# Three-scale network block: second half of the middle sum moved into the attention's first steps, weight splits of both mixtures moved into the first attention

**Trace summary.** How to read it: one execution, slowest core, us unless ns; L and a number is a source line. 1 busy time by engine, 2 the same in 40 slices (tenths; PEclk the granted TensorE clock), 3 DMA queues, 4 the chain that set the end, 5 groups by cost and what they waited for, 6 DMA issues and landing times. The chain is left out here.

```text
span 2128.0 us, 52272 instructions
## 1 busy us (share of the span) xinstructions
PE 1718.2 (81%) x16077; PEld 1191.8 (56%) x16077; DVE 1546.5 (73%) x4552; ACT 1423.0 (67%) x3231; POOL 1425.9 (67%) x1538
## 2 busy tenths in 40 slices
PE   6999999799999467777745887887775599999973
PEld 3555555588877345555532454544444477777753
DVE  5888888578887656666644888888884588888854
ACT  5777777488888445555504989899874477777750
POOL 3556556358888747777771588888878377667665
PEclk9999999699999789999956999999986799999985
DMA  6100000221111256666561111211101577777738
GB/s 117 26 0 0 0 0 1 72 70 46 46 44 48 83 161 183 176 171 182 156 246 31 37 60 60 85 63 50 54 30 39 197 234 229 235 226 227 232 118 361
DMA packets 162928, 233.72 MB, mean 110 GB/s; under 512 B 60032, under 2 KB 122741, under 8 KB 155278
## 3 DMA queue, kind: packets, MB, share of 16 engines
q1 hardware_dynamic: 134382, 170.16, 26.8%
q0 software_dynamic: 26880, 52.27, 7.3%
q10 hardware_dynamic: 1440, 8.59, 1.0%
HBM read 155.37 MB, written 79.23 MB: 110 GB/s over the span
## 5 line engine op out<-in xcount | busy, mean ns | idle before, releaser
L2603 POOL DMA_INDIRECT expert_out<-moe_yr,moe_to x448 | 494.4, 1104 | 246.8 <-issue 124.0
L1154 POOL DMA_INDIRECT expert_rows<-d_row,d_pos x392 | 383.9, 979 | 105.6 <-issue 92.8
L2518 ACT ACTIVATE moe_ah<-moe_hps,moe_w 128x512 f32<-128x512 f32 (+1 forms) x336 | 230.4, 686 | 203.2 <-PE moe_hps L2468 197.5
L2559 DVE TENSOR_TENSOR moe_hl<-moe_ah,moe_hh 128x512 fp32r<-128x512 f32 (+1 forms) x336 | 236.0, 702 | 94.4 <-ACT moe_hh L2523 88.5
L1375 PE MATMUL scales_ptps<-ident,scales_pr 113*128 113x113 f32 x512 | 98.6, 293 | 102.1 <-DVE scales_sc L1483 51.0
L550 POOL TENSOR_TENSOR window_pr<-window_pr,window_rc 113x392 f32<-113x392 f32 x128 | 108.9, 851 | 107.4 <-DVE window_rc L494 107.4
L2466 PE MATMUL moe_hps<-moe_xh,moe_w 128*128 128x512 f32 (+1 forms) x336 | 137.9, 410 | 36.1 <-DMA moe_w<-moe_split 29.5
L1375 PEld LDWEIGHTS scales_ptps<-ident,scales_pr 113*128 113x128 f32 x512 | 60.3, 148 | 151.9 <-POOL scales_pr L1614 64.4
L2478 PE MATMUL moe_yps<-moe_hh,moe_w 128*128 128x512 f32 (+1 forms) x336 | 143.7, 428 | 0.9 <-DVE moe_hl L2559 0.9
L538 POOL TENSOR_TENSOR window_sc<-window_sc,window_mx 113x392 f32<-113x392 f32 x128 | 107.8, 842 | 49.6 <-DVE window_mx L468 48.5
L2468 PE MATMUL moe_hps<-moe_xh,moe_w 128*128 128x512 f32 (+1 forms) x336 | 133.9, 398 | 0.0
(11 more groups left out here) (283 smaller groups left out, 5062.3 us busy)
## 6 DMA issues: line engine op xcount, KB each, us to landing
moe_w<-moe_split SPq DMA_DIRECT2D x56, 1026.5 KB
moe_xb<-expert_rows SPq DMA_DIRECT2D x112, 264.0 KB, 3.1
moe_w<-moe_split SPq DMA_DIRECT2D x56, 449.5 KB
c_yy<-expert_out SPq DMA_DIRECT2D x28, 448.0 KB
final_yy<-expert_out SPq DMA_DIRECT2D x28, 448.0 KB
expert_out<-moe_yr,moe_to POOLq DMA_INDIRECT x448
X<-in_x SPq DMA_DIRECT2D x32, 196.0 KB, 2.8
expert_rows<-d_row,d_pos POOLq DMA_INDIRECT x392
```

The costliest lines, as they stand in the source:

```text
L1154: pool.indirect_dma_start(out=self.rows_dram, out_offset=bass.IndirectOffsetOnAxis(ap=self.pos[j][:, i, k:k + 1], axis=0), in_=self.row[j] ...
L2518: act.activation(ah[n % NH][0:P, :], hps[n % 3][0:P, :], func, bias=bias(b, k)[0:P]).then_inc(h_done, 1)
L2559: dve.tensor_tensor(hl[n % NH][0:P, :], ah[n % NH][0:P, :], hh[n % NH][0:P, :].bitcast(F32), ALU.subtract).then_inc(hl_done, 1)
L2603: pool.indirect_dma_start(out=y_dram, out_offset=bass.IndirectOffsetOnAxis(ap=to[j][:, t:t + 1], axis=0), in_=yr[j][:, t, :], in_offset=No ...
```

**Old kernel.**

| what | value |
|---|---|
| time, median of 3 (lowest to highest) | 2124.78 us (2123.56 to 2136.17) |
| the profiled execution: time, span | 2129.76 us, 2128.0 us |
| busy share PE / DVE / ACT / POOL | 81% / 73% / 67% / 67% |
| 60 to 360 us (window attention): granted clock | 1.00; PE 47.4 to 48.0 us busy in each 50 us |
| 1079 to 1121 us (middle sum): busy | POOL 29.19 us of 42, DVE 24.64, PE 24.57, DMA share 0.81, granted clock 0.50 |
| 1121 to 1161 us (first steps of the three-scale attention): busy | ACT 16.6 us of 40, DVE 14.3, PE 22.2 |
| 1400 to 1500 us (its steady steps): busy | ACT 88.76 us of 100, DVE 85.42, POOL 82.77, PE 77.86 |

**Task.**

```python
x = L0_window_attention(x)          # [256, 128, 7, 7]: 49 tokens of 128 channels per image, 8 heads
x = L1_conv_attention(x)
t = to_tokens(x)                    # 256 * 49 = 12,544 tokens
t = t + L2_attention(layernorm(t))
t = t + L2_mixture(layernorm(t))    # 8 experts, hidden 192, top 2 of 8 per token, exact gelu
t = t + L3_attention(layernorm(t))  # keys and values at strides 1, 2, 4; mean of the three
t = t + L3_mixture(layernorm(t))    # 8 experts, hidden 512, top 2 of 8 per token, tanh gelu
x = from_tokens(t)
```

**Change tried.** Three things change together. `combine_phase` keeps the 7 units of the first half of the images; those of the second half are loaded and added inside the three-scale attention: 7 adds on GpSimd, 14 groups of transposes on TensorE (pieces of 4 and of 3 token ranges) and 14 adds into X on VectorE, in quarters 3 to 17 of its steps, with the row loads of two units issued ahead of the phase's tables. The weight splits leave both sorting phases; three `SplitLane`s do them in the window attention, one lane in each of the steps 0, 1 and 2 of every four: half of the second mixture's weights (512 columns), all of the first's (448), the other half of the second's (512). Its loops go over four steps per turn, where they went over two, and SyncE loads X four groups ahead of the compute step, where it loaded all groups at once.

```diff
+class SplitLane:
+    def __init__(self, sb, sem, name, w_in, wsplit, half, col, width, step):
+        self.w_in, self.wsplit, self.half, self.col, self.width, self.step = w_in, wsplit, half, col, width, step
+        self.raw, self.wh, self.wl = sb(f"{name}_raw", [C, width]), sb(f"{name}_wh", [C, width], F32R), sb(f"{name}_wl", [C, width])
+        self.raw_loaded, self.high, self.low = sem(f"{name}_raw_loaded"), sem(f"{name}_high"), sem(f"{name}_low")
+        self.stored = sem(f"{name}_stored")
+    def expert(self, at):
+        if at.r != self.step or not at.exists():
+            return None
+        return at.turn
+    def load(self, sp, at):
+        x = self.expert(at)
+        if x is None:
+            return
+        if due(x):
+            sp.wait_ge(self.low, x)
+        src = self.w_in[bass.ds(x, 1)].rearrange("a p c -> p (a c)") if not isinstance(x, int) else self.w_in[x]
+        sp.dma_start(self.raw[:, :], src[:, self.col:self.col + self.width]).then_inc(self.raw_loaded, 16)
+    def take_high(self, act, at):
+        x = self.expert(at)
+        if x is None:
+            return
+        act.wait_ge(self.raw_loaded, x * 16 + 16)
+        if due(x):
+            act.wait_ge(self.stored, x * 32)
+        act.activation(self.wh[:, :], self.raw[:, :], ACT.Copy).then_inc(self.high, 1)
+    def take_low(self, pool, at):
+        x = self.expert(at)
+        if x is None:
+            return
+        pool.wait_ge(self.high, x + 1)
+        if due(x):
+            pool.wait_ge(self.stored, x * 32)
+        pool.tensor_tensor(self.wl[:, :], self.raw[:, :], self.wh[:, :].bitcast(F32), ALU.subtract).then_inc(self.low, 1)
+    def store(self, sp, at):
+        x = self.expert(at)
+        if x is None:
+            return
+        sp.wait_ge(self.low, x + 1)
+        dst = self.wsplit[bass.ds(x, 1)].rearrange("a p c -> p (a c)") if not isinstance(x, int) else self.wsplit[x]
+        for part, at_col in ((self.wh[:, :].bitcast(F32), self.col), (self.wl[:, :], self.half + self.col)):
+            sp.dma_start(dst[:, at_col:at_col + self.width], part).then_inc(self.stored, 16)
+    def all_stored(self, sp):
+        sp.wait_ge(self.stored, 32 * EXPERTS)
...
+                def body(s):
+                    load(s.ahead(AHEAD))
+                    for lane in lanes:
+                        lane.load(sp, s.ahead(1))
+                        lane.store(sp, s.ahead(-1))
+                for g in range(AHEAD - LEAD):
+                    load(Step(g, g))
                 for dst, src in later:
                     sp.dma_start(dst, src).then_inc(preloaded, 16)
+                over_steps(sp, body, LEAD)
+                for lane in lanes:
+                    lane.all_stored(sp)
...
-            over_steps(pe, window_body if window else scales_body, LEAD, turn=2)
+            over_steps(pe, window_body if window else scales_body, LEAD)
...
+                    if p == 2:
+                        for lane in lanes:
+                            lane.take_low(pool, s)
...
+                    if p == 2:
+                        for lane in lanes:
+                            lane.take_high(act, s)
...
-            d.weights(sp)
+            def rows(units):
+                for u in units:
+                    if u >= NB:
+                        sp.wait_ge(z_added, u - NB + 1)
+                    for k in range(2):
+                        r0 = k * TOKENS + HALF * N
+                        src = y_dram[r0:r0 + HALF * N].rearrange("(b n) c -> b n c", n=N)
+                        sp.dma_start(yy[u % NB][:, k], src[:, u * SPAN:(u + 1) * SPAN]).then_inc(y_loaded[u % NB], 16)
+            rows(range(2))
+            d.tables(sp)
+            rows(range(2, UNITS))
             d.pads(sp)
...
+        def banks(k):
+            first, last = CUTS[k % 2]
+            return (ptps, ops_)[k % 2][:, 0:(last - first) * C], k // 2, first, last
...
+            def turn_sums(k):
+                if not 0 <= k < PIECES:
+                    return
+                bank, u, first, last_token = banks(k)
+                pe.wait_ge(z_added, u + 1)
+                if k >= 2:
+                    pe.wait_ge(joined, k - 1)
+                for i in range(first, last_token):
+                    last = pe.transpose(bank[:, (i - first) * C:(i - first + 1) * C], z[u % 2][:, i, :], ident[:, :])
+                last.then_inc(z_turned, 1)
             def body(s):
                 for p in range(PAIRS):
+                    turn_sums(quarter(s, p) - 3)
+                    if quarter(s, p) == PIECES + 6:
+                        pe.wait_ge(joined, PIECES)
                     turn(*pair(s, p, -9), pair(s, p, 3))
...
+            def join(k):
+                if not 0 <= k < PIECES:
+                    return
+                bank, u, first, last_token = banks(k)
+                n0 = u * SPAN
+                images = X[:, HALF * N:].rearrange("c (b n) -> c n b", n=N)[:, n0 + first:n0 + last_token]
+                dve.wait_ge(z_turned, k + 1)
+                dve.tensor_tensor(images, bank.rearrange("c (n b) -> c n b", b=HALF), images, ALU.add).then_inc(joined, 1)
             def body(s):
                 c = chunk(s, -4)
                 for p in range(PAIRS):
+                    join(quarter(s, p) - 4)
                     if p == 1:
...
+            def add_rows(u):
+                if not 0 <= u < UNITS:
+                    return
+                pool.wait_ge(y_loaded[u % NB], 32 * (u // NB + 1))
+                if u >= 2:
+                    pool.wait_ge(z_turned, 2 * (u - 1))
+                pool.tensor_tensor(z[u % 2][:, :, :], yy[u % NB][:, 0], yy[u % NB][:, 1], ALU.add).then_inc(z_added, 1)
             def body(s):
                 for p in range(PAIRS):
+                    if quarter(s, p) % 2 == 1:
+                        add_rows(quarter(s, p) // 2)
                     probs(*pair(s, p, -8))
...
-                    if p == 0 and due(s.g - 1) and s.g % 3 == 1 and s.g // 3 <= EXPERTS:
-                        d.split_low(pool, s.g // 3 - 1)
...
-                        if due(s.g) and s.g % 3 == 0 and s.g // 3 <= EXPERTS:
-                            d.split_high(act, s.g // 3 - 1)
...
-                if group(s - 1) and s - 1 < EXPERTS:
-                    d.split_low(pool, s - 1)
...
-                if 4 <= s < 4 + EXPERTS:
-                    d.split_high(act, s - 4)
...
-    UNITS = [(f, n0) for f in range(2) for n0 in range(0, N, SPAN)]
+    UNITS = [(0, n0) for n0 in range(0, N, SPAN)]
...
+                (w2[:, :, MOE2.bias_at:MOE2.width], a["L2_ffn_b"]), (w3[:, :, MOE3.bias_at:MOE3.width], a["L3_ffn_b"])], [
+                ("w3_left", a["L3_ffn_W"], w3, MOE3.half, 0, MOE3.half // 2, 0),
+                ("w2_all", a["L2_ffn_W"], w2, MOE2.half, 0, MOE2.half, 1),
+                ("w3_right", a["L3_ffn_W"], w3, MOE3.half, MOE3.half // 2, MOE3.half // 2, 2)])
...
```

More of the change, by code:

```diff
@@ L143, in conv_weights, with heads_phase @@
     return (w, b_in), loads
-def heads_phase(nc, sh, kind, weights, x_in, later=()):
+class SplitLane:
[42 more added lines that the diff above has]
+        sp.wait_ge(self.stored, 32 * EXPERTS)
+def heads_phase(nc, sh, kind, weights, x_in, later=(), splits=()):
     window = kind == "window"
@@ L200, in heads_phase @@
         t_mm, t_done, pv_mm, o_done, out_mm, res_done = sem("t_mm"), sem("t_out"), sem("pv_mm"), sem("o_out"), sem("out_mm"), sem("residual")
+        lanes = [SplitLane(sb, sem, *lane) for lane in splits]
         xn_ready = xn_done if window else pos_done
@@ L204, in heads_phase @@
         ZEROED = 6
+        AHEAD = 4
         block = ctx.enter_context(nc.Block(no_gpsimd_drain=True))
@@ L221, in _, with load @@
             def _(sp):
-                def load(g, j):
+                def load(at):
+                    g, j = at.g, at.r % 2
+                    if not at.exists():
+                        return
                     if due(16 * ((g - j) // 2) if isinstance(g, int) else (g - j) * 8):
@@ L228, in load @@
                     sp.dma_start(dst, src.rearrange("b c n -> c b n")).then_inc(x_loaded[j], 16)
-                over_groups(sp, load)
+                def body(s):
[5 more added lines that the diff above has]
+                    load(Step(g, g))
                 for dst, src in later:
                     sp.dma_start(dst, src).then_inc(preloaded, 16)
+                over_steps(sp, body, LEAD)
+                for lane in lanes:
+                    lane.all_stored(sp)
                 for j in range(2):
@@ L521, in scales_body @@
                         norm(s.ahead(2))
-            over_steps(dve, window_body if window else scales_body, LEAD, turn=2)
+            over_steps(dve, window_body if window else scales_body, LEAD)
             dve.wait_ge(res_done, NG)
@@ L587, in scales_body @@
                         residual(s.ahead(-1))
-            over_steps(pool, window_body if window else scales_body, LEAD, turn=2)
```

(58 more changed lines are left out.)

**Estimate beforehand.** The prediction took GpSimd to bound the middle sum, ScalarE the three-scale attention's steady steps and TensorE the window attention. Its terms, -16 + 4 + 5 - 8 - 3 + 10, gave -8 us: 2117 us, range 2100 to 2133.

**After the run.** Run time went down by 1.1%.

After the change the kernel takes 2103.1 us (median of 3, 2100.54 to 2107.4) against 2124.78 us before: ratio 0.9892, 95% interval [0.9868, 0.9916], 21.7 us less.

The account below looks back on a forecast made before the run.

Parts of the forecast that it names:

- Middle sum: Middle sum: GpSimd sets the pace at 2.28 us a unit, so seven units fewer take off 16 us.
- late tables: Start of the three-scale attention: tables issued behind four row loads delay TensorE's first product, +4 us.
- the moved adds: Three-scale attention's start: about 12 us of adds on VectorE, transposes about as much on TensorE; +5 us goes through.
- Splits out of the three-scale attention: Three-scale attention's steady steps: eight splits leave, ScalarE being 89% busy; -8 us.
- The lower bound of this term: Three-scale attention's steady steps: at least 6 us saved, from 14.83 us a step with splits against 14.58 after the last.
- Splits into the window attention: Window attention, bound by TensorE at 95% busy: the subtraction delays the probabilities, about 0.4 us a split goes through, +10 us.
- The mechanism that was feared: Window attention: GpSimd's subtraction pushes back the chain to TensorE's transposes; at worst a full 1.25 us at 24 splits, +30 us.
- Convolution attention: Convolution attention: filling steps lose 0.56 and 1.13 us eight times as the splits leave, -3 us.

**Why the change paid more than was forecast.**

The forecast was 2117 us (2100 to 2133), 8 us less than before, with a chance of 0.18 for over 1% faster. Measured were 2103.1 us, 21.7 us less: near the low end of the range, and on the side that had been given little (the ratio's interval, 0.9868 to 0.9916, lies across 0.99, so whether it is over 1% is not settled). The forecast time was 14 us too high. The misses did not cancel: 10 us of them are the window attention and 4.5 us the start of the three-scale attention, and it was the width of the range that held them. The main cause of the outcome is two savings, 16.9 us in the middle sum and 10.1 us in the steady steps of the three-scale attention, and a cost that did not come, the 10 us forecast for the splits in the window attention. With the sum alone moved the kernel took 2111.5 us, with the splits alone moved 2113.1 us, against 2122.5 us before, measured beside them.

- **Middle sum, forecast -16 us: held.** GpSimd's adds follow each other at about 2.28 us a unit; the phase fell from 42.12 to 25.18 us, 16.9 us. The DMA engines were full at the same time before (share 1.03 from 1084 to 1108 us), so that GpSimd alone sets this pace is not shown; half the units were half of either.
- **Start of the three-scale attention, forecast +4 us for late tables and +5 us for the moved adds: oversized.** TensorE's first product came 2.7 us later, and the sixth step 4.5 us later in all. The moved adds were 13.4 us of VectorE and showed with under 2 us; that fits steps that wait on a chain, with VectorE 14.3 us busy in the first 40 before. The sixth step began 74.8 to 75.5 us after the phase's start in six profiles with the moved sum, and 70.0 to 70.5 us in the two without.
- **Splits out of the three-scale attention, forecast -8 us because ScalarE was 89% busy: the size was near, the engine was wrong.** The steps gained 10.1 us. At a granted clock of 1.00 a steady step takes 14.1 us without a split. A 1.08 us copy put back alone on ScalarE makes it 14.4 us, a 2.37 us subtraction put back alone on GpSimd 15.36 us: 0.3 against 1.25 us, and 1.25 us is what a whole split cost before (43.55 us for three steps against 42.3). Part of either is hidden, but more of the copy, on the engine that was 89% busy, than of the subtraction, on the one that was 83% busy; TensorE's longest waits in these steps are for GpSimd's probabilities (49.8 us in 28 times). The Trainium skill, "Perfetto Trace Analysis", section "Identifying the Most-Contended Engine", names occupancy as the measure of the bottleneck for Vector, Scalar and GpSimd; here the two put-back runs rank the two engines the other way. The lower bound of this term, 6 us, compared steps with splits (14.83 us) with the four after the last one (14.58 us); those four held one that the last split still lengthened (15.19 us) and one at a granted clock of 0.89 (14.95 us), and the other two took 14.1 us.
- **Splits into the window attention, forecast +10 us: the step that failed.** It said that TensorE, 95% busy, sets the step and that 0.4 us of each split goes through. The delay came about as foreseen (transposes 0.49 us late, a 0.42 us wait for GpSimd), but TensorE made it up within the step: the key, value and score products closed up, and the next scores started 6.59 us after the output product as before. The step stayed at 11.38 us, the phase at 383.16 us; without the arithmetic of the splits it took 382.19 us, with the same step. What sets the step's length is not shown. TensorE's busy time was no proof of a limit: over 60 to 360 us it fell from 286.67 to 280.30 us with all steps of the same length. The same section of that page of the Trainium skill warns that matmul busy share does not measure TensorE's headroom; the traces agree.
- **The slack is half a microsecond, no more.** With the subtraction done twice the phase took 416.92 us. At a granted clock of 1.00 the second subtraction lengthened a step by 0.83 us of its 1.13 (448 columns) and by 1.15 to 1.23 us of its 1.27 (512 columns); where the transposes were 1.31 and 1.72 us late, the next scores were 0.82 and 1.23 us late. Three steps in which the granted clock fell to 0.88 were another 1.5 to 1.7 us longer. The mechanism that was feared is real; one subtraction just fits.
- **Convolution attention, forecast -3 us: not resolved.** The stage took 353.7 to 357.6 us in all kernels, with and without the splits; its change of 1.2 us lies within that.

Put together: -16.9 for the sum, +4.5 at the attention's start, -10.1 in its steady steps, 0 in the window attention are -22.5 us, against 21.7 us between the medians; the terms come from one profiled execution of each kernel. Open is why the three-scale attention with the sum alone moved lost another 3 us after its start (7.3 us in all); three of its steady steps had a granted clock of 0.79 to 0.80, where before none was below 0.89; whether that belongs to the moved sum is not shown.

**What to carry to other kernels.**

Work moved into another phase is priced by how late it makes the next hand-over and by whether the engine that waits makes that up, not by the busy shares: compare the start times, from a fixed point in the step, of what comes after. To find which of two engines a moved operation burdened, put each half back alone, and compare single steps at the same granted clock: the length of a phase mixes their cost with the steps in which the clock fell. Slack ends sharply, so work that fits almost free of charge once may cost most of its time when doubled.

**What the runs showed of the hardware that was not expected.**

TensorE's busy rows are elastic. In the window attention's loop, the 16 products of probabilities and values that start at 130.18 us before last 0.62 us; the same group in a step after, where TensorE was late (start 132.07 us), lasts 0.38 us, at the same granted clock of 1.00. From the transposes to the next scores TensorE needed 2.67 us before and 2.18 us after, and the weight load of the keys waited 16.3 us for "issue" before and 7.7 us after. The rows fit a wait of about half a microsecond inside such groups, counted as busy, in a step of 11.38 us. A subtraction of 1.13 to 1.27 us on GpSimd left the step's length as it was the first time and lengthened it by 0.83 to 1.23 us the second.

The granted clock can fall in some steps of a loop and not in others that do the same work. With the subtraction done twice, TensorE waited 1.65 us for GpSimd both in the step that starts its output product at 134.18 us, where the granted clock stayed at 1.00, and in the one at 233.31 us, where it was 0.88 over the step (0.50, the level of 1.2 GHz, from 240 to 242 us); the first took 12.61 us and the second 14.13.
